# Four-bit weight units in one transfer across 128 partitions, and split products in the order of their operands

**Profile.** The page is one execution under the profiler, slowest core; times in us unless marked ns, Lnnn a source line. Parts: engine busy times, 40 slices in busy tenths (PEclk is TensorE's granted clock), DMA queues, the critical chain, the costliest instruction groups (busy, mean ns, idle before and its releaser), DMA issues.

```text
span 115.5 us, 1670 instructions; the slowest of 8 cores (113.2 to 115.5 us)
## 1 busy us (share of the span) xinstructions
PE 86.8 (75%) x564; PEld 61.3 (53%) x564; DVE 70.1 (61%) x151; ACT 52.7 (46%) x81; POOL 38.0 (33%) x52
## 2 busy tenths in 40 slices
PE   6929999949993053349999930997647999959990
PEld 2316686734431030235979910994536577847890
DVE  0047838956609980379088998856697434773431
ACT  4066460352420535981679132929949303244200
POOL 8804063130100530680025333171375404018600
PEclk9995999999999855555799996569996899999999
DMA  3899999999999999999999999950000000000222
GB/s 75 171 253 295 268 245 386 205 201 210 205 171 223 221 162 325 199 191 224 226 223 193 276 188 215 225 130 1 0 0 0 0 6 0 0 3 0 79 91 91
DMA packets 14730, 17.84 MB, mean 154 GB/s; under 512 B 1441, under 2 KB 12449, under 8 KB 14722
## 3 DMA queue, kind: packets, MB, share of 16 engines
q1 hardware_dynamic: 14722, 17.74, 70.3%
HBM read 16.98 MB, written 0.75 MB: 154 GB/s over the span
## 4 chain that ended last, share of the span: by engine, by line
PE 28%; SPq 22%; DMA 19%; DVE 12%; issue 8%; ACT 6%; POOL 1%; DVEq 0%; POOLq 0%
SPq L249 12%; DMA row_stage<-in_x_rows 10%; DMA unit_stage<-in_ffn_units 10%; SPq L238 5%; PE acc L321 4%; PE acc L322 4%; PE acc L323 4%; PE o_bank L424 4%; PE s_bank L412 3%; DVE swapped L968 2%; PE unit_bank L477 2%; ACT v_diag L624 2%; DVE stats L882 2%; SPq L229 2%; ACT unit_stage L591 2%
## 5 line engine op out<-in xcount | busy, mean ns | idle before, releaser
L321 PE MATMUL acc<-weights,acts 128*128 128x512 f32 (+3 forms) x40 | 16.8, 421 | 2.7 <-DVE weights L918 2.1
L323 PE MATMUL acc<-weights,acts 128*128 128x512 f32 (+3 forms) x40 | 15.9, 398 | 0.0
L322 PE MATMUL acc<-weights,acts 128*128 128x512 f32 (+3 forms) x40 | 15.8, 394 | 0.0
L321 PEld LDWEIGHTS acc<-weights,acts 128*128 128x128 f32 (+2 forms) x40 | 7.6, 191 | 9.4 <-DVE acts L925 4.2
L371 PE MATMUL turn_bank<-ident,norm 128*128 128x128 f32 (+1 forms) x12 | 3.2, 418 | 11.1 <-issue 5.8
L925 DVE SCALAR_TENSOR_TENSOR acts<-x_stage,columns,acts 128x368 fp32r<-128x368 f32 x8 | 5.1, 673 | 7.8 <-ACT acts L568 7.8
L766 POOL TENSOR_TENSOR qkv<-qkv,tables 128x368 f32<-128x368 f32 x5 | 5.1, 1029 | 13.8 <-DVE swapped L968 13.8
L321 PE MATMUL acc<-hT_hi,wqkv_hi 128*128 128x368 f32 x24 | 9.4, 392 | 0.1
L591 ACT ACTIVATE unit_stage<-unit_stage 128x1024 f32<-128x1024 f32 x6 | 6.2, 1052 | 5.9 <-DMA unit_stage<-in_ffn_units 5.9
L591 ACT ACTIVATE x_stage<-x_stage 128x1024 f32<-128x1024 f32 x6 | 6.0, 1045 | 6.4 <-DMA x_stage<-in_ffn_units 6.4
L371 PEld LDWEIGHTS turn_bank<-ident,norm 128*128 128x128 f32 (+1 forms) x12 | 2.1, 217 | 12.7 <-issue 12.7
(11 more groups left out here) (132 smaller groups left out, 200.6 us busy)
## 6 DMA issues: line engine op xcount, KB each, us to landing
unit_stage<-in_ffn_units SPq DMA_DIRECT2D x12, 256.0 KB, 11.1
x_stage<-in_ffn_units SPq DMA_DIRECT2D x12, 256.0 KB, 10.5
row_stage<-in_ffn_units SPq DMA_DIRECT2D x8, 256.0 KB, 11.6
w_stage<-in_W SPq DMA_DIRECT2D x3, 512.0 KB, 10.4
w_stage<-in_Wqkv SPq DMA_DIRECT2D x3, 512.0 KB, 13.3
x_stage<-in_x_turned SPq DMA_DIRECT2D x3, 368.0 KB, 8.8
row_stage<-in_x_rows SPq DMA_DIRECT2D x2, 512.0 KB, 12.1
w_stage<-in_Wo SPq DMA_DIRECT2D x1, 1024.0 KB, 12.2
```

The lines of the kernel that those rows point to most:

```text
L321: nc.tensor.matmul(bank, lh, rh, start=first, stop=False)
L322: nc.tensor.matmul(bank, lh, rl, start=False, stop=False)
L323: return nc.tensor.matmul(bank, ll, rh, start=False, stop=last)
```

**Starting point.**

| | before |
|---|---|
| time, median of 2 runs | 119.44 us (118.59 to 120.28) |
| profiled execution, its own time | 117.29 us |
| span of its slowest core | 115.5 us |
| busy in that span: PE, PEld, DVE, ACT, POOL | 86.8, 61.3, 70.1, 52.7, 38.0 us |
| DMA | 17.84 MB in 14730 packets, 12449 of them of 512 B to 2 KB |
| chain that ended last | PE 28%, SPq 22%, DMA 19%, DVE 12%, issue 8%, ACT 6% |

**Task.**

```python
def reference(x, ...):
    # tokens: 23 patches of 16 x 64 frame values in each of 128 sequences -> 512
    x = layer_norm(x.reshape(bsz, 23, 1024), g1, b1)
    h = layer_norm(x @ W + b, g2, b2)
    # attention: 16 query heads of 32 in 4 groups, causal, rotary positions
    h = h + attention(layernorm(h), Wq, bq, Wk, bk, Wv, bv, Wo, bo)
    # FFN with a weight made of four bits, pweight and nweight: [512 out, 512 in, 4]
    soft = sigmoid(pweight) - sigmoid(nweight)
    weight = einsum('oin,n->oi', soft, exps * sigmoid(mask_weight)) * scale
    bias = round_to_4_bits(einsum('on,n->o', pbias - nbias, bexps)) * biasscale
    return h + (layernorm(h) @ weight.T + bias)
```

**Change tried.** A unit of the four-bit weights was loaded by four transfers, one for each bit, each into 32 partitions and with 8 runs of 1 KB to a partition. It is now loaded by one transfer into 128 partitions, again with 8 runs of 1 KB to a partition; a partition holds one of 16 features and one of the 8 pairs of sign and bit. `gate_sums` is made anew for this layout, with signed gates, a product with the identity and two reductions, into a tile that GpSimd clears; the matmuls that use it keep their number and shapes. In the split products of frames, projections, `Wo` and the FFN, TensorE now does the high products of the left operand first and the low*high product after them, and waits for each operand where it is first used; in the projections, `Wo` and the FFN all low*high products of a tile stand last.

```diff
--- before.py
+++ after.py
@@ -57,7 +57,9 @@
 UNIT_OUT = HID // 2
 UNIT = UNIT_OUT * BITS
 UNIT_SLOTS = 3
-UNIT_LOADS = BITS
+COLS = 2 * BITS
+FEATS = P // COLS
+PAIR = Q // FEATS
 X_GROUPS = [(0, 1), (1, 1), (2, 2), (4, 2), (6, 2)]
 WQKV_PIECES = BLOCKS // 2
 PIECE = 2 * P
@@ -65,7 +67,7 @@
 ROWS = ["L0_tok_g2", "L0_tok_b2", "L0_attn_bo"]
 COLUMNS = EXTRA * KX + 2 * KH * BITS
 GATES = 3 * BITS + 2
-ZEROED_SLOTS, ZEROED_KEYS, ZEROED_VALUES, ZEROED_PROBS = 1, 3, 4, 5
+ZEROED_GATES, ZEROED_SLOTS, ZEROED_KEYS, ZEROED_VALUES, ZEROED_PROBS = 1, 2, 4, 5, 6
 
 
 def audio_tower(nc, x_turned_in, x_rows_in, W, Wqkv, Wo, ffn_units, b_in, rows_in, gates_in, columns_in,
@@ -107,7 +109,7 @@
                     for i in range(WQKV_PIECES)]
         wo_raw = w_stage[:, 0:KH * HID].rearrange("p (k n) -> p k n", n=HID)
         slots = [unit_stage, x_stage, row_stage]
-        unit_signs = [s[:, 0:2 * UNIT].rearrange("p (a b o) -> p a b o", a=2, o=UNIT_OUT) for s in slots]
+        unit_halves = [s[:, 0:2 * UNIT].rearrange("p (g i o) -> p i g o", i=PAIR, o=UNIT_OUT) for s in slots]
 
         f_diag = x_stage[:, 2 * UNIT:2 * UNIT + KH * P].rearrange("p (k q) -> p k q", q=P)
 
@@ -123,7 +125,8 @@
         extra = columns[:, 0:EXTRA * KX].rearrange("p (k e) -> p k e", e=EXTRA)
         pbias, nbias = (columns[:, EXTRA * KX + i * KH * BITS:EXTRA * KX + (i + 1) * KH * BITS] for i in range(2))
         gates, f_col = sb("gates", [P, GATES]), sb("f_col", [P, KH])
-        gate_sums = sb("gate_sums", [P, 2, Q])
+        gate_sums = sb("gate_sums", [P, PAIR, Q])
+        signed_gates, gate_terms = sb("signed_gates", [P, COLS]), sb("gate_terms", [P, FEATS, COLS])
         exps, bexps, gate = (gates[:, i * BITS:(i + 1) * BITS] for i in range(3))
         scale, biasscale = gates[:, 3 * BITS:3 * BITS + 1], gates[:, 3 * BITS + 1:3 * BITS + 2]
 
@@ -244,9 +247,9 @@
                     sp.wait_ge(moments["x"], NT)
                 elif u >= UNIT_SLOTS:
                     sp.wait_ge(unit_acc, u - UNIT_SLOTS + 1)
-                bits = ffn_units[u].rearrange("(b i) (a n o) -> n i a b o", i=Q, a=2, n=BITS)
-                for n in range(BITS):
-                    sp.dma_start(unit_signs[u % UNIT_SLOTS][quadrant(n)], bits[n]).then_inc(unit_here[u], 16)
+                bits = ffn_units[u].rearrange("f (c o) -> (f c) o", o=UNIT_OUT).rearrange("(g p) o -> p g o", p=P)
+                slot = slots[u % UNIT_SLOTS][:, 0:2 * UNIT].rearrange("p (g o) -> p g o", o=UNIT_OUT)
+                sp.dma_start(slot, bits).then_inc(unit_here[u], 16)
 
             def load_columns():
                 sp.dma_start(columns[:], columns_in).then_inc(columns_here, 16)
@@ -315,12 +318,13 @@
 
         @block.tensor
         def _(pe):
-            def split_product(bank, lhs, rhs, first, last):
-
-                (lh, ll), (rh, rl) = lhs, rhs
-                nc.tensor.matmul(bank, lh, rh, start=first, stop=False)
-                nc.tensor.matmul(bank, lh, rl, start=False, stop=False)
-                return nc.tensor.matmul(bank, ll, rh, start=False, stop=last)
+            def high_products(bank, lhs, rights, first=False):
+
+                for n, rhs in enumerate(rights):
+                    nc.tensor.matmul(bank, lhs, rhs, start=first and n == 0, stop=False)
+
+            def low_product(bank, lhs, rhs, last):
+                return nc.tensor.matmul(bank, lhs, rhs, start=False, stop=last)
 
             def x_product(j, k):
                 t, m = TILES[j]
@@ -328,10 +332,11 @@
                     m += EXTRA
                     if k == 0:
                         pe.wait_ge(extra_lo_s, 1)
+                pe.wait_ge(x_hi_s, k + 1)
+                w_split(pe, k)
+                high_products(acc[j][0:m, :], x_hi[:, k, t:t + m], (w_hi[:, k, :], w_lo[:, k, :]), k == 0)
                 pe.wait_ge(x_lo_s, k + 1)
-                w_split(pe, k)
-                mm = split_product(acc[j][0:m, :], (x_hi[:, k, t:t + m], x_lo[:, k, t:t + m]),
-                                   (w_hi[:, k, :], w_lo[:, k, :]), k == 0, j == 0 and k == KX - 1)
+                mm = low_product(acc[j][0:m, :], x_lo[:, k, t:t + m], w_hi[:, k, :], j == 0 and k == KX - 1)
                 if k == KX - 1:
                     mm.then_inc(y_acc, 1)
 
@@ -379,12 +384,17 @@
 
             def project(n):
                 wait_for_slot(n)
+                bank, cols = acc[n % NT][:, 0:TOK], slice(n * P, (n + 1) * P)
+                pe.wait_ge(hT_hi_s, NT)
+                pe.wait_ge(wqkv_hi_s, n // 2 + 1)
+                for k in range(KH):
+                    high_products(bank, wqkv_hi[:, k, cols], (hT_hi[:, k, :],), k == 0)
+                pe.wait_ge(wqkv_lo_s, n // 2 + 1)
+                for k in range(KH):
+                    high_products(bank, wqkv_lo[:, k, cols], (hT_hi[:, k, :],))
                 pe.wait_ge(hT_lo_s, NT)
-                pe.wait_ge(wqkv_lo_s, n // 2 + 1)
-                cols = slice(n * P, (n + 1) * P)
                 for k in range(KH):
-                    mm = split_product(acc[n % NT][:, 0:TOK], (wqkv_hi[:, k, cols], wqkv_lo[:, k, cols]),
-                                       (hT_hi[:, k, :], hT_lo[:, k, :]), k == 0, k == KH - 1)
+                    mm = low_product(bank, wqkv_hi[:, k, cols], hT_lo[:, k, :], k == KH - 1)
                 mm.then_inc(slot_acc, 1)
 
             def v_turn(r):
@@ -429,10 +439,12 @@
                 t, m = TILES[j]
                 pe.wait_ge(slot_out, SLOTS)
                 pe.wait_ge(wo_lo_s, 2)
+                pe.wait_ge(oT_hi_s, j + 2)
+                for k in range(KH):
+                    high_products(acc[j][0:m, :], oT_hi[:, k, t:t + m], (wo_hi[:, k, :], wo_lo[:, k, :]), k == 0)
                 pe.wait_ge(oT_lo_s, j + 2)
                 for k in range(KH):
-                    mm = split_product(acc[j][0:m, :], (oT_hi[:, k, t:t + m], oT_lo[:, k, t:t + m]),
-                                       (wo_hi[:, k, :], wo_lo[:, k, :]), k == 0, k == KH - 1)
+                    mm = low_product(acc[j][0:m, :], oT_lo[:, k, t:t + m], wo_hi[:, k, :], k == KH - 1)
                 mm.then_inc(wo_acc, 1)
 
             def f_turn(j):
@@ -448,11 +460,14 @@
 
             def f_product(bank, j, cols):
                 m = TILES[j][1]
+                part = bank[0:m, 0:cols.stop - cols.start]
+                pe.wait_ge(f_hi_s, j + 1)
+                for k in range(KH):
+                    pe.wait_ge(wf_lo_s, k + 1)
+                    high_products(part, f_hi[:, j, k, 0:m], (wf_hi[:, k, cols], wf_lo[:, k, cols]), k == 0)
                 pe.wait_ge(f_lo_s, j + 1)
                 for k in range(KH):
-                    pe.wait_ge(wf_lo_s, k + 1)
-                    mm = split_product(bank[0:m, 0:cols.stop - cols.start], (f_hi[:, j, k, 0:m], f_lo[:, j, k, 0:m]),
-                                       (wf_hi[:, k, cols], wf_lo[:, k, cols]), k == 0, k == KH - 1)
+                    mm = low_product(part, f_lo[:, j, k, 0:m], wf_hi[:, k, cols], k == KH - 1)
                 mm.then_inc(f_acc, 1)
 
             def f_tile(j):
@@ -468,14 +483,14 @@
 
             def unit_product(u):
 
-                pe.wait_ge(gate_sums_s, BITS + 1)
+                pe.wait_ge(gate_sums_s, PAIR)
                 if u >= 2:
                     pe.wait_ge(wf_lo_s, u // 2)
-                for a in range(2):
-                    pe.wait_ge(unit_tanh, 2 * u + a + 1)
+                for i in range(PAIR):
+                    pe.wait_ge(unit_tanh, PAIR * u + i + 1)
                     for b in range(P // Q):
-                        mm = nc.tensor.matmul(unit_total[u % 2][quadrant(b), :], gate_sums[:, a, :],
-                                              unit_signs[u % UNIT_SLOTS][:, a, b, :], start=(a == 0), stop=(a == 1))
+                        mm = nc.tensor.matmul(unit_total[u % 2][quadrant(b), :], gate_sums[:, i, :],
+                                              unit_halves[u % UNIT_SLOTS][:, i, b, :], start=(i == 0), stop=(i == PAIR - 1))
                 mm.then_inc(unit_acc, 1)
 
             def spread_f_bias():
@@ -584,10 +599,10 @@
                 act.wait_ge(wqkv_here[i], 16)
                 nc.scalar.activation(wqkv_hi[:, :, i * PIECE:(i + 1) * PIECE], wqkv_raw[i], ACT.Copy).then_inc(wqkv_hi_s, 1)
 
-            def unit_tanhs(u, sign):
-
-                act.wait_ge(unit_here[u], 16 * UNIT_LOADS)
-                t = unit_signs[u % UNIT_SLOTS][:, sign]
+            def unit_tanhs(u, i):
+
+                act.wait_ge(unit_here[u], 16)
+                t = unit_halves[u % UNIT_SLOTS][:, i]
                 nc.scalar.activation(t, t, ACT.Tanh, scale=0.5).then_inc(unit_tanh, 1)
 
             def wf_high(k):
@@ -809,6 +824,7 @@
 
             def clear():
 
+                nc.gpsimd.memset(gate_sums[:], 0.0).then_inc(zeroed, 1)
                 nc.gpsimd.memset(vT[:, :, SEQ:], 0.0).then_inc(zeroed, 1)
                 nc.gpsimd.memset(qkv[:, :, TOK:], 0.0).then_inc(zeroed, 1)
```

(14 more changed lines are left out.)

**Outcome.** Change in run time: -6.1%.

| | before | after |
|---|---|---|
| time, median | 119.04 us (117.52 to 123.67, 10 runs) | 111.08 us (109.94 to 113.77, 11 runs) |
| ratio after to before | | 0.9386, 95% interval 0.9329 to 0.9442 |
| profiled execution: span of the slowest core | 115.5 us | 108.2 us |
| busy: PE, PEld, DVE, ACT, POOL | 86.8, 61.3, 70.1, 52.7, 38.0 us | 85.3, 59.9, 69.8, 52.5, 38.7 us |
| DMA | 17.84 MB in 14730 packets | 17.83 MB in 14346 packets |

No compute engine has noticeably less to do and the bytes are the same, but the DMA engines' time for them fell from 0.703 x 115.5 = 81.2 us to 0.552 x 108.2 = 59.7 us.

The account below looks back on a forecast made before the run. The prediction took loads, not arithmetic, to bound the kernel from 20 to about 56 us. It summed 119.4 - 1.8 (faster unit loads) - 0.2 (order of products) = 117.4 us, with a range of 114.4 to 119.9 us.

Parts of the forecast that it names:

- That the loads bind the kernel from 20 to 56 us: From 20 to about 56 us: loads, not arithmetic, set the pace; DMA share 1.10 in every stretch.
- a unit which comes sooner brings the projections sooner: ScalarE sits idle 6.36, 3.09 and 3.33 us for units 1, 2 and 3; earlier units bring projections earlier by as much.
- That TensorE was busy for 1.26 of 4.30 us: From 20 to about 56 us: TensorE is busy for 1.26 of 4.30 us and less, so arithmetic does not bind.
- The rate: Units' loads: from 222 GB/s to 235 (four units save 0.9 us) or 289 GB/s (4.4 us).
- the term of 1.8 us: Saving from faster loads of four units, taken between 0.9 us and some 3.5 us.
- That only four units gain: Loads: a unit of 1.05 MB takes 4.5 or 3.6 us in place of 4.7; four save 0.9 to 4.4 us.
- That part of the gain would be held back by other waits: At 289 GB/s four units save 4.4 us, of which some 3.5 get past the other waits.
- That the order of products gives about 0.2 us: Split products: new order saves 0.2 us; TensorE's 4.2 us of waits for frames' low parts are hidden behind the loads.
- The reason given: Projections and FFN: the last operand to come is a transpose or a unit, not a low part.
- The rival: Runs of 1 KB alone set the rate; later unit completion and lower TensorE clock cost 0.6 us: 120.0 us; no separate chance.

**Why the prediction was wrong.**

The prediction was 117.4 us with a range from 114.4 to 119.9 us. The kernel took 111.08 us, under the low end, so the direction was right and the size was not. The likelier outcome was put at a change within 2% (0.53), and it was 6.1%.

**The main cause.** A unit of weights used to be loaded by four transfers, each into 32 neighbouring partitions of SBUF, and such transfers hold the rate down, whatever their number and whatever the order in which they read HBM. With the whole change in place but each unit loaded by four transfers into 32 neighbouring partitions, the kernel took 119.05 us, ratio 0.9979 (0.9891 to 1.0068) to the kernel before. With two transfers into 64 neighbours it took 118.48 us, ratio 1.0033 (0.9859 to 1.0207). With four transfers into every fourth partition it took 111.57 us, ratio 0.9373 (0.9202 to 0.9545), and with four transfers into all 128 it took 111.37 us, ratio 0.9445 (0.9237 to 0.9654). So it is neither the count of transfers nor the count of partitions, but whether the partitions of one transfer lie all over SBUF. Between 20 and 60 us the slowest core moved 214 to 218 GB/s in the kernels with 32 or 64 neighbours, and 262 to 272 GB/s in the others (on all cores 212 to 242, and 249 to 276). The DMA engines did not stand idle at the low rate: their busy share was 1.06 to 1.10, so each packet took longer. From 20 us until unit 3 was there the rate rose from 213 to 284 GB/s, and that unit came 9.3 us sooner.

This is what the Trainium skill states in SBUF — State Buffer, section Door 1: The DMA port swizzle: partitions 0 to 31 reach 8 of 16 ports, 0 to 63 no more than those 8, and 0 to 127 all 16. From the 27.2 GB/s for a port that the Trainium skill has there, 8 ports give an estimate of 218 GB/s. The runs agree in size: 217 GB/s for 32 neighbours and 218 for 64 on the slowest core, with other cores at up to 242 (these windows hold other loads too), and 226 and 219 GB/s in stretches of the kernel before with units nearly alone. The same section's table puts partitions n, n+4, n+8 and so on at all 16 ports, and here they gave 262 GB/s. The runs themselves show only that the place of the partitions decides; that ports are what they share is the account of the Trainium skill. Nor did the rate double: what limits it at 284 GB/s, no run here shows.

**Point by point.**

- *That the loads bind the kernel from 20 to 56 us, and that a unit which comes sooner brings the projections sooner.* Right as to the loads. (That TensorE was busy for 1.26 of 4.30 us "and less" in every stretch was misread: from 50.5 to 55.8 us it was busy for 4.96 of 5.30 us, at a granted clock of 0.50. It was ScalarE that waited for unit 3.) Unit 3 was there 9.3 us sooner (55.8 and 46.5 us), the first projection's evacuation (ScalarE's copy of it out of PSUM) started 7.6 us sooner (58.67 and 51.08 us), and the span ended 7.3 us sooner.
- *The rate: 235 GB/s as the low end, from the stretches in which Wqkv came in, 289 GB/s as the high end, and 1.8 us taken from between.* This is the step that failed: the term of 1.8 us measured 7.6 us at the first projection's evacuation. (At 235 GB/s four units save 1.0 us and not 0.9, which changes nothing.) The 235 GB/s was read as the rate of runs of 1 KB into 128 partitions, but those transfers stood in one queue right between transfers into 32 neighbours. By the landings in the trace of before they overlapped: the last piece of Wqkv was complete at 51.4 us, and the first part of unit 3 was in at 48.0 us. And the three pieces of Wqkv, whose own transfers the change leaves alone, sped up with the rest: they were complete 6.8 us after unit 2 before (44.6 to 51.4 us) and 5.1 us after it now (38.7 to 43.7 us). So the mean over 5.9 us was that of a mixture. Its first part, 289 GB/s, was the better sign: after the change two stretches of 5 us ran at 276 and 297 GB/s, and the mean from 20 us until unit 3 was 284 GB/s, against 213 before.
- *That only four units gain, each by 0.2 to 1.1 us.* Also too small. The 7.6 MB from 20 us until unit 3 came are more than the 4.2 MB of four units, and all of it sped up from 213 to 284 GB/s. Four units at 1.1 us give 4.4 us; the stretch gave 9.3 us.
- *That part of the gain would be held back by other waits.* Right, in kind and in share: it said 3.5 of 4.4 us would get past, and of 9.3 us, 7.6 reached the first projection's evacuation; 7.2 us were left at the first scores and 7.3 us at the end. ScalarE's wait for unit 3 shrank from 3.33 to 0.20 us, so this load had stopped being what the chain follows.
- *That the order of products gives about 0.2 us.* By itself it gave nothing that can be measured: the order alone took 120.0 us, ratio 1.0114 (0.988 to 1.0349). The reason given, that a low part is never the last operand at the projections, held for the old loads and not for the new: with the new loads and the old order, TensorE waited 0.34 to 1.00 us for a low part at the first projection on six of eight cores, and with both changes on none. That kernel took 112.19 us, ratio 0.9546, against 111.08 us, ratio 0.9386, for the whole change. Whether the order brings that 1.1 us stays open, because the intervals of the ratios (0.9412 to 0.9681, and 0.9329 to 0.9442) overlap.
- *The rival, that runs of 1 KB set the rate and nothing comes sooner.* Refuted. All kernels here load the units in runs of 1 KB, and the stretch until unit 3 ran at 213 as well as at 284 GB/s.

**What in the profile before could have said it.** The DMA share stood at 1.10 in stretch after stretch, while the bytes came at 219 to 226 GB/s; earlier in the same trace, from 10 to 20 us, the same engines moved 302 GB/s at a share of 1.03 (length, busy time of PE, PEld, DVE, ACT and POOL, granted clock, DMA share, GB/s):

```profile
10.00:20.00 10.00, 9.76 (x36) 6.94 (x36) 7.09 (x18) 3.71 (x8) 2.64 (x2) 0.89 1.03 302
```

Larger packets could have made that difference as well (3.02 MB in 1418 packets there, 2.1 KB each), and the trace alone does not part the two. But the shape of the old transfers, 32 neighbouring partitions at a time, was in the diff, and it deserved a case of its own in the sum.

**What to carry to other kernels.**

Where loads bind a stretch, look at which partitions each single transfer writes: a tile filled quadrant by quadrant (or half by half) ran here at 214 to 218 GB/s, the same bytes spread over all of SBUF at 262 GB/s and more. If the layout forces groups of 32, every fourth partition did as well here as all 128 (111.57 and 111.37 us). And cost such a fix by all bytes of the stretch that share the queue with those transfers, not by their own bytes.

**What the runs showed of the hardware that was not expected.**

- Two transfers into 64 neighbouring partitions each, on the two halves of SBUF and issued one behind the other, did not add up to the rate of one transfer into 128: 218 GB/s against 272 GB/s between 20 and 60 us, and 118.48 against 111.08 us.
- Four transfers of 256 KB were as good as one of 1 MB (111.37 and 111.08 us) where all of them went through one queue in which several transfers were waiting.
- A DMA share above 1 (1.06 to 1.10) stood in the slowest core of all three kernels with neighbouring partitions, and 0.90 to 0.92 in those with spread ones. Once the loads had stopped setting the pace, the share fell because the queue ran dry (0.65 from 46.5 to 53 us of after), so the rate is read from stretches in which it doesn't.
